# Groups of 16 tiles in eight slots each, multiplied on quarters of the array in a graph layer

## The chip, the cores and the metric

The kernel runs on one core of a Trainium2 chip. Its time is the device time of one execution in microseconds (us). Five engines work side by side, each through its own instructions in order, and meet at semaphores: TensorE (PE) multiplies matrices, VectorE (DVE) and ScalarE (ACT) do elementwise work and sums along a row, GpSimd (POOL) issues the gathers, SyncE (SP) the other transfers.

## What is computed

A graph attention layer with 6250 nodes, 206250 edges sorted by destination, 256 features a node and 128 an edge:

```
h = relu(layernorm(x))
a = leaky_relu(sum(((h @ Wn.T + bn)[src] + edge_attr @ We.T + be) * attn), 0.01)
a = exp(a - segment_max(a, dst)[dst])
a = a / (segment_sum(a, dst)[dst] + 1e-16)
out = x + relu(segment_sum((h @ Wn.T + bn)[src] * a, dst))
```

## The kernel before

**Tiles, slots and groups.** Edges are cut into 1612 tiles of 128, one edge a partition. As they are sorted by destination, a tile touches few nodes in a row; the kernel gives every tile REACH = 7 slots, one for each node from its first on. 18 tiles are a group (TILES), so a group has 126 slots (SLOTS), which fit the 128 rows of an accumulator. There are 90 groups; the last has 10 tiles.

**Two kinds of groups.** In 69 groups the normalized rows h of the source nodes are fetched from a table in HBM: POOL issues one indirect DMA a tile (L646) into `rows`, which holds two groups. These are gathered groups. For the 21 dense groups no rows are fetched. DVE prepares for every tile a one-hot matrix `low_hot` and a weighted one `keyed` (`prepare`, L776 and L778), PE multiplies them (`build`, L997), ACT copies the result into `built` (L1171), and PE multiplies `built` with the whole table in 49 matmuls of 128x126 by 128x257 (`multiply_table`, L1008). Scores of dense sources come by `gather_scores` (L986, matmuls with 49 columns) and `pick_scores` on DVE.

**A gathered group's way.** When the rows have landed, DVE adds the score parts and masks them by slot (`gathered_masked`, first instruction L674). PE transposes the masked scores (`turn_masked`, L957), DVE takes the maximum of each slot (`maximum`), PE spreads it (`spread_maximum`, L963), DVE subtracts it (`shift_down`, L716), and ACT writes the exponentials into `weights` (`exponentials`, L1136), in two halves of 9 tiles. `weights` has 126 columns for each tile, zero but for the tile's own 7, so that the product of tile i with its rows adds to the slots of tile i alone. `multiply` (L975) is a row of 18 matmuls of 128x126 by 128x257 that accumulate in `t_rows_sum`. The 257th column of rows is one and gives the sum of the exponentials. ACT copies the result to `sums` (`keep_sums`).

**Output blocks.** 49 blocks of 128 nodes. A block takes 3 or 4 groups: `block_maximum`, `spread_block` (L1018), `block_choice` (L822, L828), `sum_block` (L1031, one matmul a group), then a transpose (L1039), a product with Wn (L1046) and the store.

**Order.** There is a step k for every gathered group. Each engine's instructions for it are written out by hand, with phase = k mod 3. A dense group is begun over three steps (its scores) and built in the next three: in phase 0 its tiles are prepared and built, 7 of the 49 matmuls follow, and the others fill phases 1 and 2. In every phase PE places part of this work ahead of `sum_block` and `multiply(k)`, and part behind. A block is done in a step when its groups are ready. So three gathered groups and one dense group make a cycle. The waits around the change:

- POOL gathers the first half of group k when the first half of group k-2's product is through, and the second half likewise.
- ACT writes half h of the weights of k when half h of the product k-1 is through.
- PE begins product k when ACT has copied product k-1, and each half when its weights are there.

## Time and profile before

| | |
|---|---|
| median of 3 runs | 1868.55 us (1866.24 to 1869.1) |
| the profiled execution | 1863.83 us |
| its span, first to last instruction | 1861.9 us |
| busy: PE, DVE, POOL, ACT | 85%, 65%, 64%, 28% |
| mean granted clock of TensorE | 0.962 |
| product of gathered tiles (L975) | 554.8 us of PE |
| product with the table (L1008) | 479.9 us of PE |
| gathers (L646) | 1183.6 us of POOL |

A busy share is an average over the span. What limits a stretch is read from what the engines wait for there. PE shows each fp32 matmul as two instructions, so a group's product is 36 of them. The ends of matmuls are modelled and overlap the next start a little; intervals between starts are the safer reading.

### The profile page before, as it was taken

The numbers are of one execution on the slowest core, as the hardware profiler recorded it, in microseconds if no ns is written. First come the engines' busy times: TensorE is split into PE (matmuls) and PEld (weight loads), VectorE is DVE, ScalarE is ACT, GpSimd is POOL, SyncE is SP. The second block draws the span as 40 slices with busy tenths as digits, with TensorE's granted clock in tenths as the row PEclk, the third lists the DMA queues.
The fourth block names the chain that finished last, engine by engine and source line by source line (L and its number), as shares of the span: only waits on it lengthen the run. The fifth ranks groups of instructions, "written<-read, shape, count | busy, mean of one in ns | idle before, by whom it ended". The sixth has DMA issues, their size and how long they took to land.

```text
span 1861.9 us, 25675 instructions
## 1 busy us (share of the span) xinstructions
PE 1574.3 (85%) x7078; PEld 1234.6 (66%) x7078; DVE 1217.7 (65%) x6259; ACT 515.1 (28%) x1178; POOL 1189.2 (64%) x1252
## 2 busy tenths in 40 slices
PE   0166989989899898998989989899898999989985
PEld 0054767767677686776767668676676766867763
DVE  7466576676666767576665766657666586665652
ACT  4111232323323233231331423314223141331210
POOL 1477766566676667666667666666666757666670
PEclk9878999999999999999999999999999999999997
DMA  7765756655666566665666556665566655666550
GB/s 226 218 186 160 203 172 182 175 164 165 188 188 182 144 184 187 180 178 155 176 176 196 163 159 189 193 180 170 155 189 178 192 155 170 184 192 167 153 144 26
DMA packets 315648, 323.29 MB, mean 174 GB/s; under 512 B 38280, under 2 KB 270512, under 8 KB 315504
## 3 DMA queue, kind: packets, MB, share of 16 engines
q0 software_dynamic: 59232, 163.09, 31.5%
q1 hardware_dynamic: 256272, 158.54, 28.9%
q8 instruction: 59, 0.97, 0.2%
q14 instruction: 85, 0.70, 0.1%
HBM read 308.67 MB, written 12.85 MB: 173 GB/s over the span
## 4 chain that ended last, share of the span: by engine, by line
PE 67%; DVE 16%; issue 6%; POOL 4%; DMA 2%; ACT 1%; DVEq 0%; POOLq 0%
PE t_rows_sum L975 26%; PE t_dense_sum L1008 17%; PE t_built L997 9%; PE t_block L1031 5%; PE t_picked L986 4%; POOL rows L646 4%; DVE keyed L778 4%; DMA rows<-row_table,src_idx 2%; PE t_block L1046 2%; DVE block_masked L798 2%; DVE block_max L802 2%; DVE block_masked L789 2%; DVE low_hot L776 2%; PE t_block L1018 1%; DVE block_diag L807 1%
## 5 line engine op out<-in xcount | busy, mean ns | idle before, releaser
L646 POOL DMA_INDIRECT rows<-row_table,src_idx x1234 | 1183.6, 959 | 630.9 <-issue 368.9
L975 PE MATMUL t_rows_sum<-rows,weights 128*126 128x257 f32 (+1 forms) x2468 | 554.8, 383 | 2.2 <-ACT weights L1136 2.2
L975 PEld LDWEIGHTS t_rows_sum<-rows,weights 128*126 128x126 f32 (+1 forms) x2468 | 467.8, 190 | 78.3 <-issue 1.9
L1008 PE MATMUL t_dense_sum<-t_rows,built 128*126 128x257 f32 x2058 | 479.9, 383 | 0.0
L1008 PEld LDWEIGHTS t_dense_sum<-t_rows,built 128*126 128x126 f32 x2058 | 380.4, 190 | 57.6
L658 DVE CUSTOM_DVE_ANT_0 attr<-attr,beside 128x128 f32<-128x128 f32 x1612 | 340.7, 282 | 13.4 <-DMA attr<-in_edge_attr 13.3
L997 PE MATMUL t_built<-keyed,low_hot 128*128 128x343 f32 x756 | 282.7, 503 | 15.4 <-ACT built L1171 7.3
L997 PEld LDWEIGHTS t_built<-keyed,low_hot 128*128 128x128 f32 x756 | 129.6, 202 | 141.8 <-DVE keyed L778 68.4
L1171 ACT COPY built<-t_built 128x343 f32<-128x343 f32 x378 | 177.3, 475 | 155.1 <-PE t_built L997 138.6
L778 DVE TENSOR_TENSOR keyed<-high_pick,beside 128x343 f32<-128x343 f32 x378 | 189.7, 502 | 0.0
L776 DVE TENSOR_SCALAR low_hot<-beside,split 128x128 f32<-128x128 f32 x378 | 131.0, 347 | 46.3 <-PE t_built L997 43.7
L1136 ACT ACTIVATE weights<-masked 128x63 f32<-128x63 f32 x138 | 27.9, 252 | 433.5 <-DVE masked L716 433.5
L658 DVE DVE_READ_ACCUMULATOR2_ANT attr_dot<- 128x1 f32 x1612 | 132.6, 82 | 0.0
L701 DVE TENSOR_REDUCE top<-t_max 126x1 f32<-126x128 f32 x90 | 25.9, 288 | 162.6 <-PE t_max L957 162.6
L1031 PE MATMUL t_block<-sums,choose 126*128 126x257 f32 (+1 forms) x356 | 92.7, 403 | 33.3 <-DVE choose L828 32.6
L1155 ACT COPY sums<-t_rows_sum 126x257 f32<-126x257 f32 (+1 forms) x69 | 25.8, 374 | 306.1 <-PE t_rows_sum L975 306.1
L849 DVE SCALAR_TENSOR_TENSOR gained<-bn_bc,total,t_block 128x256 f32<-128x256 f32 x49 | 23.5, 479 | 132.9 <-PE t_block L1046 127.6
L1031 PEld LDWEIGHTS t_block<-sums,choose 126*128 126x128 f32 (+1 forms) x356 | 67.6, 198 | 57.7 <-issue 39.9
L1202 ACT ACTIVATE mean<-t_block,total 128x256 f32<-128x256 f32 x49 | 23.2, 474 | 287.9 <-DVE total L839 287.9
L957 PE MATMUL t_max<-ident,masked 128*126 128x128 f32 x90 | 27.1, 301 | 79.8 <-DVE masked L687 79.8
L986 PEld LDWEIGHTS t_picked<-t_rows,low_pick 128*128 128x128 f32 x756 | 92.1, 197 | 1.1
L986 PE MATMUL t_picked<-t_rows,low_pick 128*128 128x49 f32 x756 | 92.3, 294 | 0.0
(110 smaller groups left out, 1180.2 us busy)
## 6 DMA issues: line engine op xcount, KB each, us to landing
attr<-in_edge_attr SPq DMA_DIRECT2D x179, 576.0 KB
src_wide<-in_src_rows SPq DMA_DIRECT2D x42, 576.0 KB, 5.2
rows<-row_table,src_idx POOLq DMA_INDIRECT x1234
x_here<-in_x SPq DMA_DIRECT2D x48, 128.0 KB
out<-gained SPq DMA_DIRECT2D x48, 128.0 KB
row_table<-t_rows SPq DMA_DIRECT2D x4, 903.0 KB
t_rows<-in_x SPq DMA_DIRECT2D x4, 896.0 KB, 11.3
row_table<-t_rows SPq DMA_DIRECT2D x2, 1032.0 KB
```

Of the source, the lines that this page charges most:

```text
L646: pool.indirect_dma_start(rows[:, (k % 2) * TILES + i, :], None, table, bass.IndirectOffsetOnAxis(ap=src_idx[:, k % 4, i:i + 1], axis=0)). ...
L658: last = nc.vector.tensor_tensor_reduce(attr[:, s, j, :], attr[:, s, j, :], v_bc, 1.0, 0.0, ALU.mult, ALU.add, attr_dot[:, place, t:t + 1])
L776: nc.vector.tensor_scalar(low_hot[:, s, :], low_iota, split[:, 0, i:i + 1], None, ALU.is_equal)
L778: nc.vector.tensor_tensor(keyed[:, s, :, :], high_pick[:, i, :].unsqueeze(1).to_broadcast([P, REACH, BLOCKS]), w, ALU.mult).then_inc(prepa ...
L789: nc.vector.scalar_tensor_tensor(block_masked[:, 0:r].rearrange("p (t j) -> p t j", j=REACH), base_bc[:, t:t + n].unsqueeze(2).to_broadcas ...
L798: last = nc.vector.scalar_tensor_tensor(block_masked[:, at:at + w], block_masked[:, at:at + w], MASKED, max_row[:, to:to + w], ALU.mult, A ...
L975: mm = pe.matmul(t_sum[0:r, :], weights[:, i * SLOTS:i * SLOTS + r], rows[:, (k % 2) * TILES + i, 0:D + 1], start=(i == 0), stop=(i == n - 1))
L986: mm = pe.matmul(t_picked[:, i * BLOCKS:(i + 1) * BLOCKS], low_pick[:, i * P:(i + 1) * P], t_rows[:, :, SCORE], start=True, stop=True)
L997: pe.matmul(t_built[n % 2][:, 0:REACH * BLOCKS], low_hot[:, n % 3, :], keyed[:, n % 3, :, :].rearrange("p s b -> p (s b)"), start=True, st ...
L1008: mm = pe.matmul(t_dense[0:SLOTS, :], built[:, j, :], t_rows[:, j, 0:D + 1], start=(j == 0), stop=(j == BLOCKS - 1))
L1031: mm = pe.matmul(t_nodes, choose[0:r, i, :], sums[0:r, g % RING, :], start=(i == 0), stop=(i == len(here) - 1))
L1171: nc.scalar.copy(built[:, :, i * REACH:(i + 1) * REACH], t_built[n % 2][:, 0:REACH * BLOCKS].rearrange("p (s b) -> p b s", s=REACH)).then_ ...
```

## The change

A group has 16 tiles, and each tile 8 columns (PITCH) of which 7 are used, so a group fills 128 slots. Four tiles in a row share one quarter of 32 accumulator rows. A tile's weights are now 32 columns (QUARTER), zero but for its own 8, and its matmul is 128x32 by 128x257 into its quarter. The product goes over the tiles so that neighbours in time use different quarters: tiles 0, 4, 8, 12, then 1, 5, 9, 13, and so on. Each quarter has its own accumulation.

The halves are gone from the weights and the product: one exponential instruction for the group, one count for the product, one wait of POOL for a group's 16 gathers. DVE clears the eighth column of each tile in `built` once; the first dense product waits for that. In phase 0, 11 tiles are prepared and built ahead of `multiply` where there were 12, and 5 after it where there were 6.

With 16 tiles a group, there are 101 groups (the last has 12 tiles), 24 of them dense and 77 gathered, with 384 and 1228 tiles (378 and 1234 before). The 49 blocks take 197 group parts, 178 before. `AGAIN_TILES` belongs to a second way of computing for inputs whose edges fall outside the slots, which is not run here.

```diff
-TILES = 18
+TILES = 16
 REACH = 7
-SLOTS = TILES * REACH
+PITCH = 8
+SLOTS = TILES * PITCH
+QUARTER = 32
+ABREAST = P // QUARTER
+DEEP = QUARTER // PITCH
...
-        weights = main_sb("weights", [P, TILES * (SLOTS + REACH)])
+        weights = main_sb("weights", [P, TILES * (QUARTER + PITCH)])
...
                 for k, g in enumerate(plan.gathered):
                     pool.wait_ge(src_in[k % 4], 16 * (k // 4 + 1))
+                    if k >= 2:
+                        pool.wait_ge(multiplied, k - 1)
                     for h in range(2):
-                        if k >= 2:
-                            pool.wait_ge(multiplied, 2 * (k - 2) + h + 1)
                         for i in plan.half(g, h):
...
+                    dve.wait_ge(counted, 7)
+                    empty = built[:].rearrange("p b (t j) -> p b t j", j=PITCH)[:, :, :, REACH:PITCH]
+                    nc.vector.memset(empty, 0.0).then_inc(empty_cleared, 1)
...
                     if phase == 0 and cur is not None:
-                        prepare(cur, range(8, 12))
+                        prepare(cur, range(8, 11))
...
                     g = plan.gathered[k]
-                    n, r = plan.count(g), plan.rows(g)
+                    n = plan.count(g)
                     if k:
                         pe.wait_ge(sums_ready, k)
-                    for h in range(2):
-                        pe.wait_ge(weights_ready, 2 * k + h + 1)
-                        for i in plan.half(g, h):
-                            mm = pe.matmul(t_sum[0:r, :], weights[:, i * SLOTS:i * SLOTS + r],
-                                           rows[:, (k % 2) * TILES + i, 0:D + 1], start=(i == 0), stop=(i == n - 1))
-                        mm.then_inc(multiplied, 1)
+                    pe.wait_ge(weights_ready, k + 1)
+                    for deep in range(DEEP):
+                        for a in range(ABREAST):
+                            i = a * DEEP + deep
+                            if i < n:
+                                at = a * DEEP * (QUARTER + PITCH) + deep * QUARTER
+                                mm = pe.matmul(t_sum[a * QUARTER:(a + 1) * QUARTER, :], weights[:, at:at + QUARTER],
+                                               rows[:, (k % 2) * TILES + i, 0:D + 1], start=(deep == 0),
+                                               stop=(deep == DEEP - 1 or i == n - 1))
+                    mm.then_inc(multiplied, 1)
...
-                    for h in range(2):
-                        here = plan.half(g, h)
-                        if k:
-                            act.wait_ge(multiplied, 2 * (k - 1) + h + 1)
-                        on_diagonal = weights[:].rearrange("p (i k) -> p i k", k=SLOTS + REACH)[:, here[0]:here[-1] + 1, 0:REACH]
-                        nc.scalar.activation(on_diagonal,
-                                             masked[:, q % 2, here[0] * REACH:(here[-1] + 1) * REACH]
-                                             .rearrange("p (t j) -> p t j", j=REACH), ACT.Exp).then_inc(weights_ready, 1)
+                    if k:
+                        act.wait_ge(multiplied, k)
+                    on_diagonal = weights[:].rearrange("p (i k) -> p i k", k=QUARTER + PITCH)[:, 0:n, 0:PITCH]
+                    nc.scalar.activation(on_diagonal, masked[:, q % 2, 0:n * PITCH].rearrange("p (t j) -> p t j", j=PITCH),
+                                         ACT.Exp).then_inc(weights_ready, 1)
```

PE in a step of phase 0, from the spread of the slot maxima on. `t_built` is what `build` makes, `t_rows_sum` the product of the gathered group, `t_block` the output block. Before:

```order
L963 MATMUL t_max<-top_diag,ones 128x126 [waits diag_ready]
L997 MATMUL t_built<-keyed,low_hot 128x343 [waits build_kept,prepared] x6
L1031 MATMUL t_block<-sums,choose 128x257 [waits choice_ready,sums_ready,drop_ready]
L1031 MATMUL t_block<-sums,choose 128x257 [waits choice_ready,sums_ready] x2
L975 MATMUL t_rows_sum<-rows,weights 126x257 [waits weights_ready,sums_ready]
L975 MATMUL t_rows_sum<-rows,weights 126x257 x8
L975 MATMUL t_rows_sum<-rows,weights 126x257 [waits weights_ready]
L975 MATMUL t_rows_sum<-rows,weights 126x257 x8
L1039 MATMUL t_block<-ident,mean 128x128 [waits averaged]
L1039 MATMUL t_block<-ident,mean 128x128
L997 MATMUL t_built<-keyed,low_hot 128x343 [waits build_kept,prepared] x6
```

The same place after the change:

```order
L971 MATMUL t_max<-top_diag,ones 128x128 [waits diag_ready]
L1009 MATMUL t_built<-keyed,low_hot 128x343 [waits build_kept,prepared] x5
L1044 MATMUL t_block<-sums,choose 128x257 [waits choice_ready,sums_ready,drop_ready]
L1044 MATMUL t_block<-sums,choose 128x257 [waits choice_ready,sums_ready] x2
L1044 MATMUL t_block<-sums,choose 128x257 [waits choice_ready,dense_kept]
L986 MATMUL t_rows_sum<-rows,weights 32x257 [waits weights_ready,sums_ready]
L986 MATMUL t_rows_sum<-rows,weights 32x257 x15
L1052 MATMUL t_block<-ident,mean 128x128 [waits averaged]
L1052 MATMUL t_block<-ident,mean 128x128
L1009 MATMUL t_built<-keyed,low_hot 128x343 [waits build_kept,prepared] x5
```

Five builds stand on either side of the product where there were six, and the product is one piece of 16 matmuls with 32 output rows in place of two pieces of 9.

POOL at its third and fourth group of gathers. Before:

```order
L646 DMA rows<-row_table,src_idx 128x258 [waits multiplied,src_in2]
L646 DMA rows<-row_table,src_idx 128x258 x8
L646 DMA rows<-row_table,src_idx 128x258 [waits multiplied]
L646 DMA rows<-row_table,src_idx 128x258 x8
L646 DMA rows<-row_table,src_idx 128x258 [waits multiplied,src_in3]
```

After:

```order
L651 DMA rows<-row_table,src_idx 128x258 [waits multiplied,src_in2]
L651 DMA rows<-row_table,src_idx 128x258 x15
L651 DMA rows<-row_table,src_idx 128x258 [waits multiplied,src_in3]
L651 DMA rows<-row_table,src_idx 128x258 x15
L651 DMA rows<-row_table,src_idx 128x258 [waits multiplied,src_in0]
```

The wait in the middle of a group is gone; the one at its head now asks for the whole product.

## Rows read from the trace of the kernel before

**Rows 1.** The page: busy time of the engines, and the chain that ended last.

```profile
PE 1574.3 (85%) x7078; PEld 1234.6 (66%) x7078; DVE 1217.7 (65%) x6259; ACT 515.1 (28%) x1178; POOL 1189.2 (64%) x1252
...
PE 67%; DVE 16%; issue 6%; POOL 4%; DMA 2%; ACT 1%; DVEq 0%; POOLq 0%
```

**Rows 2.** The page's costliest groups: count | busy us, mean ns | idle before them, its cause.

```profile
L646 POOL DMA_INDIRECT rows<-row_table,src_idx x1234 | 1183.6, 959 | 630.9 <-issue 368.9 <-PE t_rows_sum L975 202.7 <-DMA src_idx<-in_src_cols 59.3
L975 PE MATMUL t_rows_sum<-rows,weights 128*126 128x257 f32 (+1 forms) x2468 | 554.8, 383 | 2.2 <-ACT weights L1136 2.2
L1008 PE MATMUL t_dense_sum<-t_rows,built 128*126 128x257 f32 x2058 | 479.9, 383 | 0.0
```

**Rows 3.** One cycle: length; PE, PEld, DVE, ACT, POOL busy; clock, DMA share, GB/s.

```profile
961.30:1038.22 76.92, 69.66 (x324) 54.73 (x323) 51.96 (x270) 22.56 (x51) 51.84 (x54) 1.00 0.63 178
```

**Rows 4.** PE in order of time: start us, length us, what, count of instructions.

```profile
179.02 7.98 PE L975 MATMUL t_rows_sum<-rows,weights 128*126 128x257 f32 x36
...
801.08 7.98 PE L975 MATMUL t_rows_sum<-rows,weights 128*126 128x257 f32 x36
...
828.67 7.98 PE L975 MATMUL t_rows_sum<-rows,weights 128*126 128x257 f32 x36
...
848.12 7.98 PE L975 MATMUL t_rows_sum<-rows,weights 128*126 128x257 f32 x36
...
878.50 6.67 PE L975 MATMUL t_rows_sum<-rows,weights 128*126 128x257 f32 x30
...
961.30 7.98 PE L975 MATMUL t_rows_sum<-rows,weights 128*126 128x257 f32 x36
969.12 0.38 PE L1039 MATMUL t_block<-ident,mean 128*128 128x128 f32 x2
969.33 4.26 PE L997 MATMUL t_built<-keyed,low_hot 128*128 128x343 f32 x12
...
985.32 7.98 PE L975 MATMUL t_rows_sum<-rows,weights 128*126 128x257 f32 x36
...
996.18 2.13 PE L986 MATMUL t_picked<-t_rows,low_pick 128*128 128x49 f32 x18
998.13 0.29 PE L957 MATMUL t_max<-ident,masked 128*126 128x128 f32 x1
...
1008.03 7.98 PE L975 MATMUL t_rows_sum<-rows,weights 128*126 128x257 f32 x36
...
1038.22 2.12 PE L975 MATMUL t_rows_sum<-rows,weights 128*126 128x257 f32 x9
...
1734.54 7.98 PE L975 MATMUL t_rows_sum<-rows,weights 128*126 128x257 f32 x36
```

**Rows 5.** POOL in order of time: one gather a row, the idle time before it in brackets.

```profile
65.62 1.10 POOL L646 DMA_INDIRECT rows<-row_table,src_idx  x1 [59.30 <-DMA src_idx<-in_src_cols]
...
160.52 0.95 POOL L646 DMA_INDIRECT rows<-row_table,src_idx  x1 [0.30 <-issue]
...
966.12 0.94 POOL L646 DMA_INDIRECT rows<-row_table,src_idx  x1 [9.04 <-PE t_rows_sum L975]
...
987.39 0.95 POOL L646 DMA_INDIRECT rows<-row_table,src_idx  x1 [0.31 <-issue]
...
1819.83 0.94 POOL L646 DMA_INDIRECT rows<-row_table,src_idx  x1 [0.30 <-issue]
```

**Rows 6.** DVE in order of time: first use of rows in three steps, a pick of scores.

```profile
163.40 0.19 DVE L674 TENSOR_TENSOR score_sum<-attr_dot,rows 128x18 f32<-128x18 f32 x1 [2.13 <-issue]
...
944.50 0.18 DVE L674 TENSOR_TENSOR score_sum<-attr_dot,rows 128x18 f32<-128x18 f32 x1
...
992.98 0.19 DVE L674 TENSOR_TENSOR score_sum<-attr_dot,rows 128x18 f32<-128x18 f32 x1 [2.19 <-issue]
...
998.40 0.62 DVE L756 TENSOR_TENSOR picked<-t_picked,high_pick 128x441 f32<-128x441 f32 x1 [4.55 <-PE t_picked L986]
```

More of the change, by code:

```diff
@@ L672, in scores @@
                         else:
[L673 removed]
+                            dve.wait_ge(weights_ready, plan.gathered.index(before) + 1)
                     nc.vector.tensor_tensor(score_sum[:, q % 2, 0:n], attr_dot[:, place, 0:n], from_src, ALU.add
@@ L1079, in _ @@
                         if phase == 0:
-                            build(cur, range(6, 12))
+                            build(cur, range(6, 11))
                         if phase == 1:
@@ L1094, in _ @@
                         if phase == 0:
-                            build(cur, range(12, TILES))
+                            build(cur, range(11, TILES))
                         if phase == 1:
```

54 lines of the change are left out of this document (28 added, 26 removed).

## Prediction

> **What bounds the kernel now.** I read the page's busy line first: TensorE (PE) is busy 85% of the span, VectorE (DVE) 65%, GpSimd (POOL) 64%; the chain that ended last runs through PE for 67% of its length [rows 1]. The table of lines then says on what PE spends itself: 555 us in the product of gathered tiles, L975, 480 us in the dense product, L1008 [rows 2]. The window of one whole cycle of three steps (961.30 to 1038.22) has PE busy 69.7 of 76.9 us [rows 3]. So PE bounds, with some 7 us of waiting in a cycle. POOL is second and nearer than its 64% says: it is not counted busy between two gathers. From 966.12 to 987.39 it issues 17 further gathers, 1.251 us each [rows 5], of which only 0.95 counts. 1234 gathers fill 1544 us, and PE holds it up for another 202.7 us in all [rows 2].
>
> **The unit of the sum.** I count from one start of L975 to the next. Step 3 starts at 179.02, step 63 at 1734.54 [rows 4]: 20 cycles of three steps, 77.8 us each. The shown ones have these intervals (phase 0 to 1, 1 to 2, 2 to 0):
> A, an output block in phase 2: 24.0, 22.7, 30.2. B, a block in phase 1: 27.6, 19.5, 30.4 [rows 4].
> Phase 0 has a block in every cycle.
>
> **The group count.** 1612 tiles make 90 groups of 18 now, 101 of 16 after. Dense groups go from 21 to 24, steps that gather from 69 to 77. Steps 3 to 72 are then 23 cycles where there were 20. A dense product takes 49 matmuls whether a group has 16 or 18 tiles, so 3 more dense groups add 147 matmuls of 0.466 us (479.9/1029, rows 2), 69 us of PE work. This and the further rounds of maxima, copies and sums are inside the intervals, which I multiply by 23 in place of 20.
>
> **m, the new product.** Call m the time of one group's product. Now it is 7.8 us, from 961.30 to the next work at 969.12: 18 tiles, 36 instructions, since the trace shows each fp32 matmul as two (2468 for 1234 tiles) [rows 2, 4]. That is 0.217 us a half, for 257 columns; after, there are 32 halves of 257 columns. The trace of before has no product on a quarter of the array, so m is bounded: below by four abreast, 32 x 0.217 / 4 = 1.7 us; above by none abreast, 32 x 0.217 = 6.9. I take 3.5, for two reasons. First, the two halves of one tile use the same quarter and stand next to each other in the program. If matmuls start in program order, the second half waits for the first, and only then can the next tile's first half start beside it: two abreast, 32 x 0.217 / 2 = 3.5. Second, the nearest row on how fast pairs of load and matmul can follow each other is L986: 18 halves of 49 columns from 996.18 to the next work at 998.13, 0.108 a pair, though 49 columns stream in 0.04 [rows 4]. 32 such pairs are 3.5 us too. (A load of 32 columns may be shorter, hence the lower bound.)
>
> The rows show weight loads under running matmuls: in the shown cycle loads take 54.7 us and matmuls 69.7, together far over its 76.9 [rows 3]. The Trainium skill ("TensorE: Matmul & The Clock Gate", What overlaps and what doesn't) says that loads overlap running matmuls only where they address other rows of the array. All loads here use all rows, and they overlap; the trace disagrees, so I let it weigh little. By the rule the time would be that of the last case under rival 3.
>
> **Each interval by PE and DVE.** From each, 7.8 goes and m comes. 0 to 1 also loses one build (12 halves in 4.1 us at 969.33, so 0.7 a tile) and a pick of two halves (0.2). 1 to 2 loses 0.2. 2 to 0 loses one tile prepared and built, 0.7. That leaves A: 15.3+m, 14.7+m, 21.7+m, and B: 18.9+m, 11.5+m, 21.9+m. With m = 3.5 a cycle is 62.2 (A) and 62.8 (B).
>
> **What is late next: the gathers.** POOL holds two groups of rows, and gathers for step k+2 after step k's product. Now it is let go after half the product, 3.9 us in; after, at the end, m = 3.5 in: the merged wait costs nothing at this m. Then come 0.3 us, 16 x 1.251 = 20.0 us of issues, and the landing: from the last issue's end (160.52+0.95) to DVE's first use at 163.40 it is 1.9 us, from 988.34 to 992.98 it is 4.6 [rows 5, 6]; I take 3.5. From first use to product: phase 0, 944.50 to 961.30, less 0.7, is 16.1 [rows 4, 6]; phase 2, 0.8 for the masking and then 998.40 to 1008.03, is 10.4 (the 4.6 between waits for PE's picks, which come earlier by then) [rows 4, 6]. So two steps by POOL are 39.9+m into phase 0 and 34.2+m into phase 2.
> The longest loop now mixes both. A: 0 to 2 by POOL (37.7), 2 to 0 by PE (25.2): 62.9. B: 0 to 1 by PE (22.4), 1 to 0 by POOL (43.4): 65.8. Half the cycles are of each kind: 64.3.
>
> **Sum.** Start: nothing stalls POOL before step 3, so 8 fewer tiles bring its product from 179.02 to 179.02-10.0-0.7 = 168.3. Cycles: 23 x 64.3 = 1479. End: from the start of step 72, m and 0.3, 43 issue periods for the last 44 tiles (53.8), and what now follows the last issue (1819.83 to the span's end 1861.9, 42.1) less 2 for the shorter last product: 98. Span 1745. The profiled execution was 1863.83 against a span of 1861.9, 1.9 more, so 1747; the median of the runs, 1868.55, lies 4.7 above that execution. I predict 1750 us.
> Things I put at nothing: the memset of the empty columns (one instruction, in step 0, after which DVE waits for rows); 128 in place of 126 columns; one exponential over the group for two over its halves. Both lie on the path to the product with at most 0.1 us a step.
> DVE has 52.0 of the cycle's 76.9 us now [rows 3]; with two tiles fewer a group it has less, and fits in 64.
>
> The rows cannot price a switch between whole-array and quarter products, twice a step. I bound it by 0 and 0.3 us (a lone matmul's record, at 998.13 [rows 4]), so up to 1 us a cycle on PE's intervals, 23 in all. The Trainium skill ("TensorEngine Tiling (Array Packing)", Key Properties) says that a change of tiling mode drains the engine, which speaks against zero. No run here shows it yet.
>
> **Rivals.**
> 1. *Four abreast*, m = 1.7. A is then 59.3 and B 62.2 by the same loops, but POOL's own 48 tiles need 60.1 a cycle, so 61.2 on average: 23 x 61.2 + 168 + 96 = 1672, and 1678 as a median. For it: four separate quarters, no shared output. Against: the order of the halves, and the 0.108. A further limit is POOL alone: 65.62 + 1228 x 1.251 + 42 = 1644. The Trainium skill ("TensorE: Matmul & The Clock Gate", Measured speedup vs the span model) has quarter products start about 4 ns apart; that is this rival, and its 2.38 for three tiles with 512 columns does not say of fp32 pairs.
> 2. *Two and a bit less*: m between 4.5 and 5.7, as loads or switches eat part of it. The loops give cycles of 66.5 to 69.2, the time 1800 to 1865. For it: loads take 0.169 us each now (54.7/323 [rows 3]), which two short streams may not cover. Against: a load now brings 32 columns in place of 126.
> 3. *None abreast*, the change's aim missed; slower. m = 6.9: PE's intervals rule again, A 72.4, B 73.0. 23 x 72.7 + 172 + 104 = 1948, about 1955. For it: the three extra dense groups and eight extra steps are sure, and the 7 us of waiting in a cycle stay. Against: output partitions differ, and nothing in the program ties one quarter to another. The point from which it decides: break-even needs (1861.9-168-99)/23 = 69.3 a cycle, m = (69.3-52.0)/3 = 5.8 us, 0.36 us a tile against 0.434 now. If loads also stopped running beside matmuls, m is 32 x (0.217+0.169) = 12.4, a cycle 89 and the time about 2330; I give that 2 of the 19 in 100.
>
> **Chances.** Forecast (m 3 to 4.5) 45%, four abreast (m under 3) 23%, part 13%, none or worse 19%. The forecast's own range is 1715 to 1795: landing 1.9 or 4.6 moves it by 25 either way, m and the switches by 20. Over all, 1655 to 1855: it leaves out rival 3 and the edges of the other two. Runs tell 0.2% (4 us) apart: faster 0.79, within it 0.02, slower 0.19.
>
> **What would show it.** The product's 32 halves from first start to the next work: 3.5 us (1.7, 6.9). POOL's wait for the product falls from 202.7 to under 130 us; DVE's first use of rows follows POOL's last issue directly in most phase 0 steps. The dense line rises from 480 to about 550 us. I am wrong if DVE's order, not rows or PE, starts the phase 0 step late, or if landings get longer at the higher rate (178 GB/s in the shown cycle [rows 3]).

## The result, and the profile after it

| | before | after |
|---|---|---|
| median of 4 runs, us | 1868.82 (1866.24 to 1874.38) | 1797.3 (1791.1 to 1803.03) |
| ratio, 95% interval | | 0.9613 (0.9574 to 0.9652) |
| profiled execution, us; span | 1863.83; 1861.9 | 1796.32; 1794.5 |
| one cycle of three steps, mean, us | 77.8 | 66.55 |
| one product, start to the next work, us | 7.8 | 1.90 |

The change makes the kernel 3.9% faster. The forecast was 1750 with 1655 to 1855: direction and range hold, the time is 47 us over the forecast. The product took 1.90 us where 3.5 was forecast, and the cycle nevertheless came out 2.2 us slower. These two errors are what the rest is about.

The page of after: busy time, the chain that ended last, then its costliest groups (count | busy us, mean ns | idle before them, its cause).

```profile
PE 1338.3 (75%) x7455; PEld 947.3 (53%) x7455; DVE 1269.8 (71%) x6461; ACT 522.9 (29%) x1185; POOL 1180.7 (66%) x1246
...
PE 36%; DVE 24%; POOL 18%; issue 13%; DMA 3%; ACT 2%; DVEq 0%; POOLq 0%
...
L1021 PE MATMUL t_dense_sum<-t_rows,built 128*128 128x257 f32 x2352 | 555.1, 387 | 0.6 <-issue 0.6
...
L1009 PE MATMUL t_built<-keyed,low_hot 128*128 128x343 f32 x768 | 333.0, 575 | 13.2 <-ACT built L1182 6.2
...
L986 PE MATMUL t_rows_sum<-rows,weights 128*32 128x257 f32 x2456 | 155.8, 395 | 1.5 <-ACT weights L1148 1.5
...
L1052 PE MATMUL t_block<-ident,mean 128*128 128x128 f32 x98 | 25.9, 355 | 107.0 <-ACT mean L1213 107.0
```

Against [rows 1, 2]: the gathered product falls from 554.8 to 155.8 us, the dense one rises from 479.9 to 555.1, and PE ends the chain over 36% of its length, where it was 67%. No engine bounds alone any more; GpSimd's 1228 gathers, one in 1.251 us, would fill 1536 of the 1794.5 us. The last row is the new thing: 98 small matmuls that turn the mean of an output block, and PE is idle for 107.0 us in front of them.

PE in order of time (start, length, what, count, [idle before it and its cause]), one cycle with a block in phase 1 and one with a block in phase 2:

```profile
912.51 1.95 PE L986 MATMUL t_rows_sum<-rows,weights 128*32 128x257 f32 x32
917.93 0.69 PE L1052 MATMUL t_block<-ident,mean 128*128 128x128 f32 x2 [3.47 <-ACT mean L1213]
918.41 4.63 PE L1009 MATMUL t_built<-keyed,low_hot 128*128 128x343 f32 x10
...
938.04 1.95 PE L986 MATMUL t_rows_sum<-rows,weights 128*32 128x257 f32 x32
941.96 0.44 PE L1052 MATMUL t_block<-ident,mean 128*128 128x128 f32 x2 [1.97 <-ACT mean L1213]
942.24 3.21 PE L1021 MATMUL t_dense_sum<-t_rows,built 128*128 128x257 f32 x14
...
953.52 1.96 PE L986 MATMUL t_rows_sum<-rows,weights 128*32 128x257 f32 x32
955.42 0.33 PE L965 MATMUL t_max<-ident,masked 128*128 128x128 f32 x1
...
980.68 1.95 PE L986 MATMUL t_rows_sum<-rows,weights 128*32 128x257 f32 x32
986.10 0.69 PE L1052 MATMUL t_block<-ident,mean 128*128 128x128 f32 x2 [3.47 <-ACT mean L1213]
...
1021.78 1.51 PE L986 MATMUL t_rows_sum<-rows,weights 128*32 128x257 f32 x24
```

Three things are to be seen. The product takes 955.42 - 953.52 = 1.90 us, 0.059 a half. Of the 5.4 us from the phase 0 product (912.51) to the turn (917.93), 3.47 are idle; before, the turn followed its product at once [rows 4, 961.30 and 969.12]. And 10 build halves then take 4.63 us, 0.46 each, where 12 took 4.26, 0.36 each [rows 4]. The windows of the same stretches say why (length; PE, PEld, DVE, ACT, POOL busy; granted clock, DMA share, GB/s):

```profile
918.41:922.88 4.47, 4.47 (x12) 2.42 (x12) 3.19 (x11) 2.15 (x5) 3.25 (x5) 0.71 1.03 289
912.51:1046.40 133.89, 108.47 (x607) 77.91 (x606) 98.48 (x504) 41.05 (x93) 91.76 (x96) 0.94 0.63 181
```

Directly behind the idle 3.47 us the granted clock is 0.71 of full speed, a mixture of the two levels 1.2 and 2.4 GHz; over both cycles it is 0.94, where it was 1.00 in the cycle of [rows 3]. Over steps 3 to 72 it is 0.94 too, and in the kernel before, over its steps 3 to 63, 0.98. So a wait of 3.5 us costs about one more, and it is followed by such a clock nearly every time: in 21 of the 22 steps that wait 3.3 to 3.6 us for the mean, going by the 5 us from the turn on. Behind a wait of 2 us it is so in 3 of 9 steps; at 942.24, above, it is not, and 14 dense halves take their usual 3.21 us.

POOL and DVE, for the landing of gathers and for what DVE has ahead of the mean. First POOL, the last gather of a group, which feeds a phase 0 and a phase 2 step; then DVE in order of time:

```profile
959.66 0.95 POOL L651 DMA_INDIRECT rows<-row_table,src_idx  x1 [0.30 <-issue]
...
1002.23 0.95 POOL L651 DMA_INDIRECT rows<-row_table,src_idx  x1 [0.30 <-issue]
```

```profile
964.89 0.19 DVE L679 TENSOR_TENSOR score_sum<-attr_dot,rows 128x16 f32<-128x16 f32 x1 [2.89 <-issue]
...
980.00 0.28 DVE L663 CUSTOM_DVE_ANT_0 attr<-attr,beside 128x128 f32<-128x128 f32 x1
...
984.99 0.15 DVE L840 TENSOR_SCALAR total<-t_block 128x1 f32<-128x1 f32 x1
...
1007.53 0.19 DVE L679 TENSOR_TENSOR score_sum<-attr_dot,rows 128x16 f32<-128x16 f32 x1
```

DVE comes to the rows 4.3 us after the last issue has ended (960.61 to 964.89 and 1003.18 to 1007.53), for a different reason each time. In phase 0 it has stood idle for 2.89 us and starts as soon as the rows are there: the semaphore event of the last row is at 964.81, so the landing takes 4.2 us where 3.5 was taken. In phase 2 it has not been idle at all: the last row was in at 1004.96, 1.8 us after the issue, and DVE was busy with dot products of the edge attributes (L663) until 1007.53. And between 980.00 and 984.99 DVE works off 24 of these dot products before it takes the block's total (L840), on which ACT's mean and with it PE's turn at 986.10 wait. Before, PE spent those five microseconds in the product of 7.8 us.

### The profile page after: what moved, and what is told of

The parts are those of the page before. It is cut to its first block, busy times and chain, and to the rows that moved or that the text cites. A ratio compares the mean times of both kernels' runs of the same rounds, so it can differ in the third digit from the quotient of the medians.

```text
span 1794.5 us, 26862 instructions
## 1 busy us (share of the span) xinstructions
PE 1338.3 (75%) x7455; PEld 947.3 (53%) x7455; DVE 1269.8 (71%) x6461; ACT 522.9 (29%) x1185; POOL 1180.7 (66%) x1246
## 4 chain that ended last, share of the span: by engine, by line
PE 36%; DVE 24%; POOL 18%; issue 13%; DMA 3%; ACT 2%; DVEq 0%; POOLq 0%
POOL rows L651 18%; PE t_built L1009 12%; PE t_dense_sum L1021 11%; DVE attr L663 6%; DVE keyed L783 4%; PE t_rows_sum L986 3%; DMA rows<-row_table,src_idx 3%; PE t_picked L998 3%; PE t_block L1044 2%; DVE low_hot L781 2%; DVE block_masked L803 2%; DVE block_max L807 2%; DVE choose L833 2%; DVE block_masked L794 1%; PE t_block L1059 1%
## 5 line engine op out<-in xcount | busy, mean ns | idle before, releaser
L1021 PE MATMUL t_dense_sum<-t_rows,built 128*128 128x257 f32 x2352 | 555.1, 387 | 0.6 <-issue 0.6
L1021 PEld LDWEIGHTS t_dense_sum<-t_rows,built 128*128 128x128 f32 x2352 | 442.2, 194 | 68.7 <-issue 7.4
L663 DVE CUSTOM_DVE_ANT_0 attr<-attr,beside 128x128 f32<-128x128 f32 x1612 | 341.4, 283 | 13.4 <-DMA attr<-in_edge_attr 13.3
L1009 PE MATMUL t_built<-keyed,low_hot 128*128 128x343 f32 x768 | 333.0, 575 | 13.2 <-ACT built L1182 6.2
L1009 PEld LDWEIGHTS t_built<-keyed,low_hot 128*128 128x128 f32 x768 | 161.3, 236 | 155.3 <-DVE keyed L783 75.2
L986 PE MATMUL t_rows_sum<-rows,weights 128*32 128x257 f32 x2456 | 155.8, 395 | 1.5 <-ACT weights L1148 1.5
L965 PE MATMUL t_max<-ident,masked 128*128 128x128 f32 (+1 forms) x101 | 33.2, 329 | 141.8 <-DVE masked L692 141.8
L663 DVE DVE_READ_ACCUMULATOR2_ANT attr_dot<- 128x1 f32 x1612 | 134.6, 84 | 0.0
L1044 PE MATMUL t_block<-sums,choose 128*128 128x257 f32 (+1 forms) x394 | 102.7, 406 | 36.2 <-DVE choose L833 35.3
L986 PEld LDWEIGHTS t_rows_sum<-rows,weights 128*32 128x32 f32 x2456 | 74.4, 112 | 70.9 <-issue 31.4
L1044 PEld LDWEIGHTS t_block<-sums,choose 128*128 128x128 f32 (+1 forms) x394 | 76.3, 201 | 63.3 <-issue 41.8
L1052 PE MATMUL t_block<-ident,mean 128*128 128x128 f32 x98 | 25.9, 355 | 107.0 <-ACT mean L1213 107.0
L721 DVE TENSOR_TENSOR masked<-masked,t_max 128x128 f32<-128x128 f32 (+1 forms) x101 | 28.9, 286 | 104.0 <-PE t_max L971 103.9
```

Of the source, the lines that this page charges most:

```text
L663: last = nc.vector.tensor_tensor_reduce(attr[:, s, j, :], attr[:, s, j, :], v_bc, 1.0, 0.0, ALU.mult, ALU.add, attr_dot[:, place, t:t + 1])
L965: pe.transpose(t_maxT[0:n, :], masked[:, q % 2, 0:n], ident[:]).then_inc(maxT_ready, 1)
L986: mm = pe.matmul(t_sum[a * QUARTER:(a + 1) * QUARTER, :], weights[:, at:at + QUARTER], rows[:, (k % 2) * TILES + i, 0:D + 1], start=(deep ...
L1009: pe.matmul(t_built[n % 2][:, 0:REACH * BLOCKS], low_hot[:, n % 3, :], keyed[:, n % 3, :, :].rearrange("p s b -> p (s b)"), start=True, st ...
L1021: mm = pe.matmul(t_dense[0:SLOTS, :], built[:, j, :], t_rows[:, j, 0:D + 1], start=(j == 0), stop=(j == BLOCKS - 1))
L1044: mm = pe.matmul(t_nodes, choose[0:r, i, :], sums[0:r, g % RING, :], start=(i == 0), stop=(i == len(here) - 1))
```

## The experiments

Two questions: what does a product on quarters cost, and what ate the time that its quickness should have saved?

**Group size alone.** The kernel before, with groups of 16 tiles and products on the whole array. Edit against before:

```diff
-TILES = 18
+TILES = 16
-AGAIN_TILES = 12
+AGAIN_TILES = 8
```

> The kernel of before with groups of 16 tiles and nothing else: seven slots a tile, 112 rows, whole-array products in two halves. Theory (the group count alone costs, the quarters alone gain): m, the product of a group, 6.9 us; the cycle of three steps near 72.7 us as worked out for the third rival; time 1930 to 1965 us. Rival (the smaller groups themselves bring the gain, because POOL is let go sooner and each chain of a step is shorter): time under 1868. Dense line 550 us in both.

Measured: 1931.63 us (1929.97 to 1934.51), ratio 1.0331 (1.0296 to 1.0366). Its page, the same two groups:

```profile
L975 PE MATMUL t_rows_sum<-rows,weights 128*112 128x257 f32 x2456 | 555.5, 384 | 1.4 <-ACT weights L1136 1.4
...
L1008 PE MATMUL t_dense_sum<-t_rows,built 128*112 128x257 f32 x2352 | 546.5, 383 | 0.5 <-ACT built L1171 0.5
```

The smaller groups cost 63 us, nearly what the forecast counted for the three more dense groups (69 us of PE, [rows 2]): on this kernel, PE-bound, PE time is nearly time. The run gives the whole price; that it is the price of these dense groups, and not in part of the eight more steps, rests on the dense line, 546.5 us for 479.9. The quarters then gain 134 us (1931.63 to 1797.3), from 400 us less of busy PE in their line.

**The order of the matmuls: one quarter after the other.** Edit against after:

```diff
-                    for deep in range(DEEP):
-                        for a in range(ABREAST):
+                    for a in range(ABREAST):
+                        for deep in range(DEEP):
```

> The changed kernel with the product in tile order 0, 1, 2, ...: four tiles in a row use the same quarter. Theory (the gain comes from neighbours in different quarters, and neighbours in one quarter wait for each other): product 6 to 6.9 us in place of 1.9, time 1900 to 1960 us. Rival (a 128x32 matmul is quick by itself, wherever the next one goes): product stays near 1.9 us and the time near 1797. A rival between, that two halves of one tile can run beside each other: product about 3.5 us, time about 1830.

Measured: 1838.55 us (1835.85 to 1844.01), ratio 0.9834 (0.9798 to 0.987). PE in order of time:

```profile
921.46 0.44 PE L1052 MATMUL t_block<-ident,mean 128*128 128x128 f32 x2 [0.80 <-ACT mean L1213]
921.73 3.63 PE L1009 MATMUL t_built<-keyed,low_hot 128*128 128x343 f32 x10
...
1005.36 4.63 PE L986 MATMUL t_rows_sum<-rows,weights 128*32 128x257 f32 x32
1009.92 3.31 PE L1021 MATMUL t_dense_sum<-t_rows,built 128*128 128x257 f32 x14
```

The product takes 1009.92 - 1005.36 = 4.56 us, 0.143 a half: neither the 0.217 of no overlap nor the 0.059 of after, and between the 3.5 and the 6 us that had been expected for it. So turns over the quarters are what makes the product short, but even neighbours in one quarter are quicker than on the whole array; why, no run tells. The rows show something else, which pointed to the next experiments. This product is 2.7 us longer, yet PE waits for the mean only 0.80 us, the ten build halves take 3.63 again, and the interval from phase 0 to 1 is *shorter* than in after (22.7 against 24.1 on average over steps 6 to 72). A longer product hides the wait that a short one lays bare.

**Two quarters in turn, then the other two.** Edit against after:

```diff
-                    for deep in range(DEEP):
-                        for a in range(ABREAST):
+                    for pair in range(2):
+                        for deep, a in [(deep, 2 * pair + j) for deep in range(DEEP) for j in range(2)]:
```

> The changed kernel with the product in turns over quarters 0 and 1 for eight tiles, then over 2 and 3. Tile order in one quarter gave 4.6 us for 32 halves (0.143 each), turns over four 1.8 (0.056). If halves in different quarters only hide behind each other, two abreast give 0.072 a half, 2.3 us. If four in turn are bound by issue and not by the stream, two give the same 1.8 us. If quarters need more than two to overlap at all, it stays above 3.5 us. Time 1790 to 1815.

**Half the columns.** In this kernel the product covers 128 of the 257 columns from the second group on, so half of the gathered features are left out of the sums:

```diff
-                                mm = pe.matmul(t_sum[a * QUARTER:(a + 1) * QUARTER, :], weights[:, at:at + QUARTER],
-                                               rows[:, (k % 2) * TILES + i, 0:D + 1], start=(deep == 0),
+                                mm = pe.matmul(t_sum[a * QUARTER:(a + 1) * QUARTER, (0 if k == 0 else D + 1 - P):D + 1], weights[:, at:at + QUARTER],
+                                               rows[:, (k % 2) * TILES + i, (0 if k == 0 else D + 1 - P):D + 1], start=(deep == 0),
```

> The changed kernel, but from the second gathered group on the product computes only the last 128 of its 257 columns, so half of the features are left out. It asks what holds a half at 0.056 us in turns over four quarters. Streaming theory: product near half, 0.9 to 1.1 us. Theory of a fixed price for a pair of load and matmul, whatever the columns: it stays at 1.7 to 1.9 us.

Measured, one run each: two quarters 1791.93 us, half the columns 1786.82. PE in order of time, two quarters and then half the columns:

```profile
944.77 2.84 PE L986 MATMUL t_rows_sum<-rows,weights 128*32 128x257 f32 x32
947.54 0.33 PE L965 MATMUL t_max<-ident,masked 128*128 128x128 f32 x1
```

```profile
946.20 1.09 PE L986 MATMUL t_rows_sum<-rows,weights 128*32 128x128 f32 x32
947.22 0.33 PE L965 MATMUL t_max<-ident,masked 128*128 128x128 f32 x1
```

The two quarters in turn take 947.54 - 944.77 = 2.77 us, none of the values that had been expected (2.3, 1.8, or more than 3.5); the time is in the expected range. Half the columns take 947.22 - 946.20 = 1.02 us, as the streaming theory had it. A half takes, by its neighbours: whole array 0.217 us, one quarter again and again 0.143, two in turn 0.087, four in turn 0.059. Of four in turn with half the columns it is 0.032. So the streaming of columns sets most of the product, not a floor for each pair of load and matmul. And a product of 2.77, 1.90 or 1.02 us gives nearly one and the same time: between these lengths it hardly matters any more (one run each of the two new ones).

**The total ahead of the dots.** Edit against after, in DVE's program; it moves block_total to before the attributes' dots in every phase:

```diff
+                    if b is not None:
+                        block_total(b)
                     if k < STEPS:
                         for of, h in plan.dots[k]:
                             dots(of, h)
-                    if b is not None:
-                        block_total(b)
```

> The changed kernel with block_total ahead of DVE's row of dots, nothing else moved. PE now waits 107 us for ACT's mean, which waits for DVE's block_total, which stands behind 24 (or 16) dots. In both theories this wait falls under 20 us. Theory (the dots as a whole were covered by the long product; in phase 0 the next builds wait for prepared tiles behind the same dots): the wait mostly moves to t_built<-keyed, and the time falls by 10 to 45 us, to 1750 to 1787. Rival (the mean's wait is itself the loss): 3.5 us less in each of 24 phase 0 steps and 2 in the 12 phase 1 steps with a block, about 100 us less, under 1710.

Measured: 1827.25 us (1824.43 to 1835.42), ratio 0.9782 (0.975 to 0.9814): 30 us slower than after, a miss. PE in order of time:

```profile
922.91 0.74 PE L1009 MATMUL t_built<-keyed,low_hot 128*128 128x343 f32 x2
927.80 0.94 PE L1009 MATMUL t_built<-keyed,low_hot 128*128 128x343 f32 x1 [4.15 <-DVE keyed L783]
```

PE's wait for the mean is gone (1.2 us in all), but in phase 0 the dots now stand between the total and the last four tiles that DVE prepares for the builds. PE begins to build and runs out of tiles 4.15 us long (97.0 us in all). The five microseconds of dots had only moved from in front of one thing that PE needs to in front of the next. The theory had named this place and yet expected a shorter time. What the trace shows beside the longer one: a wait of 4.15 us in phase 0 in place of 3.47, an interval from phase 0 to 1 of 25.3 us in place of 24.0, and a granted clock of 0.92 in place of 0.94, the last two over steps 3 to 72. No run divides the 30 us among them.

**Total and preparing, both ahead of the dots.** Edit against after:

```diff
+                    if b is not None:
+                        block_total(b)
+                    if phase == 0 and cur is not None:
+                        prepare(cur, range(12, TILES))
                     if k < STEPS:
                         for of, h in plan.dots[k]:
                             dots(of, h)
-                    if b is not None:
-                        block_total(b)
...
-                    if phase == 0 and cur is not None:
-                        prepare(cur, range(12, TILES))
```

> As the run before, with the last four prepared tiles of phase 0 ahead of the dots too. Theory (cover lost over DVE's dots): the interval from product 0 to product 1 falls from 22 to 25.5 us by 3.5 to 4.5, the cycle by about as much, since the gathers for the next phase 0 start when product 1 ends; time 1797 less 24 x 3 to 4, about 1705 to 1735, and 15 or more us under the run before. Rival (POOL's two groups and the landing set the cycle, PE's wait lay beside them): within 10 us of the run before, and both within 20 us of 1797.

Measured: 1734.18 us (1729.28 to 1741.99), ratio 0.9277 (0.9248 to 0.9307), 63 us better than after. PE in order of time, phase 0 with a block, and a dense row of phase 1 that the next but one experiment is compared with:

```profile
873.27 1.95 PE L986 MATMUL t_rows_sum<-rows,weights 128*32 128x257 f32 x32
875.15 0.44 PE L1052 MATMUL t_block<-ident,mean 128*128 128x128 f32 x2
875.43 3.63 PE L1009 MATMUL t_built<-keyed,low_hot 128*128 128x343 f32 x10
...
898.01 3.20 PE L1021 MATMUL t_dense_sum<-t_rows,built 128*128 128x257 f32 x14
```

The turn follows the product at once, and ten build halves are back at 3.63 us. Interval 0 to 1 is 20.7 us (24.1 in after, both over steps 6 to 72), the cycle 63.8 (66.55). The cycle gains less than that interval, since 1 to 2 is now a microsecond longer, 17.4 for 16.3.

**The same order on the kernel before**, to see whether it is good in itself or only because the cover is gone:

```diff
+                    if b is not None:
+                        block_total(b)
+                    if phase == 0 and cur is not None:
+                        prepare(cur, range(14, TILES))
...
-                    if b is not None:
-                        block_total(b)
...
-                    if phase == 0 and cur is not None:
-                        prepare(cur, range(14, TILES))
```

> The kernel of before with the order of e4_prepare_first: block_total and phase 0's last prepared tiles ahead of the dots. Theory (PE's long product of 7.8 us covers the dots, so there is nothing to win): within 10 us of before, or slower, since DVE then waits for PE's sum of the block with the dots behind. Rival (the old order was simply bad, whatever the product): faster by 30 us or more, as the changed kernel gains 63.

Measured: 1916.01 us (1911.95 to 1921.62), ratio 1.0255 (1.0222 to 1.0288). Its waits (us in total, times, longest):

```profile
POOL rows L646 <- PE t_rows_sum L975: 245.0, 52, 11.1
DVE low_hot L776 <- PE t_built L997: 171.0, 45, 7.4
```

The edit that gains 63 us on after costs 49 on before. There the dots were the work that DVE did while PE was in its long product. Placed ahead, the preparing waits for PE to free its buffers (171.0 us), and the dots stand behind it. Together with the product quarter by quarter, which was longer and hid the wait again, this shows the loss of cover as the cause of these 63 us, and not an order that had been poor all along. The new order with nothing but a longer product was not run.

**Only in phase 0, and in phase 1 with half of the dots ahead.** Two variants of the order, against after. First, total and preparing ahead of the dots in phase 0, total behind them in phases 1 and 2; second, in phase 1 the total after the first two rows of dots:

```diff
+                    if b is not None and phase == 0:
+                        block_total(b)
+                    if phase == 0 and cur is not None:
+                        prepare(cur, range(12, TILES))
...
-                    if b is not None:
+                    if b is not None and phase != 0:
                         block_total(b)
```

The second differs from the first by this:

```diff
-                    if k < STEPS:
-                        for of, h in plan.dots[k]:
-                            dots(of, h)
+                    for of, h in (plan.dots[k] if k < STEPS else [])[0:2]:
+                        dots(of, h)
                     if b is not None and phase != 0:
                         block_total(b)
+                    for of, h in (plan.dots[k] if k < STEPS else [])[2:]:
+                        dots(of, h)
```

> The order of e4_prepare_first in phase 0 alone: block_total and the last prepared tiles ahead of the dots there, block_total behind the dots in phases 1 and 2 as in the changed kernel. In e3_total_first DVE stood up to 6.6 us in phase 1 before block_total, waiting for PE's sum of the block, with its dots behind. Theory (ahead of the dots helps only where DVE reaches it after PE's sum; in phase 1 it turns cover into a wait): the interval product 1 to 2 goes back from 17.2 to about 16.3, a cycle loses 0.5 to 1.5 us more, time 1700 to 1725. Rival (the wait of DVE in phase 1 is idle time beside the gathers and costs nothing): 1730 to 1738, as e4.

> As e5, and in phase 1 block_total stands after the first 16 dots, ahead of the last 8. Theory (there PE waits about 2 us for the mean, in half the cycles): up to 1 us less a cycle than e5, 5 to 25 us in all. Rival (the next phase 0 waits for its gathers, which start at product 1, ahead of this place): within 4 us of e5.

Measured: 1755.57 us (1752.5 to 1759.09), ratio 0.938 (0.935 to 0.9411), and 1754.98 (1747.98 to 1763.03), ratio 0.938 (0.9342 to 0.9417). The first is 21 us slower than with the total ahead everywhere, while both accounts had expected it at that time or below. That is a miss of both: the interval from phase 1 to 2 rises from 17.4 to 18.0 us, where the theory had it fall. The second lies within the spread of the first. PE of the first in order of time, phase 1 with a block:

```profile
903.98 1.95 PE L988 MATMUL t_rows_sum<-rows,weights 128*32 128x257 f32 x32
907.90 0.58 PE L1054 MATMUL t_block<-ident,mean 128*128 128x128 f32 x2 [1.97 <-ACT mean L1215]
908.27 4.78 PE L1023 MATMUL t_dense_sum<-t_rows,built 128*128 128x257 f32 x14
```

The windows of that stretch (columns as above), first of this kernel, whole and from the turn on, then of the same work in the one with the total ahead everywhere:

```profile
903.98:912.89 8.91, 6.94 (x49) 5.10 (x49) 4.56 (x38) 1.11 (x3) 4.88 (x6) 0.81 0.91 263
907.90:912.89 4.99, 4.99 (x16) 4.16 (x17) 0.77 (x4) 0.58 (x2) 3.79 (x4) 0.66 1.04 298
```

```profile
895.85:901.05 5.20, 5.20 (x49) 3.87 (x49) 4.99 (x38) 1.18 (x3) 2.05 (x3) 1.00 0.31 57
```

The same 49 matmuls take 8.9 us or 5.2: 1.97 of the difference is the wait for the mean, and the other 1.7 goes with the clock, which is 0.81 over this stretch and 1.00 without the wait. From the turn on it is 0.66, and fourteen dense halves take 4.78 us against 3.20. This is the dear case: of the seven waits of 2 us in this kernel three have a low clock behind them, the other four cost themselves alone.

**No wide loads.** The 512 KB loads of source numbers for the dense groups run while gathers land. Here they are left out after the first dense group (later ones work with its numbers):

```diff
+                    if d:
+                        return
...
-                    act.wait_ge(src_wide_in, 16 * (n + 1))
+                    act.wait_ge(src_wide_in, 16 * min(n + 1, 2))
```

> The changed kernel without the 512 KB broadcast loads of the dense groups' source numbers after the first dense group (their scores are then picked by stale numbers; everything else is kept). The phase 0 step in the changed kernel uses its gathered rows 4.3 to 5.8 us after POOL's last issue, where it is 1.9 when nothing else is loaded. Theory (the landing waits behind these loads): about 2 us after the last issue, and a cycle that waits for the gathers loses 2 to 3.5 us, time 1715 to 1755. Rival (the landing waits behind the loads of edge attributes, or is as long by itself under the gathers' own traffic): 4 us or more still, time within 15 us of 1797.

Measured: 1772.89 us (1766.54 to 1776.86), ratio 0.9473 (0.9438 to 0.9508), 24 us better than after, between the two accounts. By the semaphore events, rows for phase 0 land 3.7 us after the last issue on average (1.8 to 5.3) instead of 4.4 (1.8 to 5.7), and DVE waits for them in 12 cycles instead of 24. The wide loads are thus part of the longer landing. What the rest is (the attributes' loads, the gathers' own traffic) no run separates. In phase 2 of after they land 2.0 us after the last issue on average.

**The product ahead of the block's sum, and work of PE between sum and turn.** PE multiplies first, then sums the block, then builds two tiles (phase 0) or does three dense matmuls (phases 1, 2), and only then turns the mean. DVE has the order of the kernel at 1734.18, with two more tiles prepared before the total. Its edit against that kernel:

```diff
-                        prepare(cur, range(11, 12))
+                        prepare(cur, range(11, 14))
...
-                        prepare(cur, range(12, TILES))
+                        prepare(cur, range(14, TILES))
...
+                    if g is not None:
+                        multiply(k)
...
-                    if g is not None:
-                        multiply(k)
+                    if cur is not None:
+                        if phase == 0:
+                            build(cur, range(11, 13))
+                        if phase == 1:
+                            multiply_table(cur, cut[3], cut[3] + 3)
+                        if phase == 2:
+                            multiply_table(cur, cut[6], cut[6] + 3)
...
-                            build(cur, range(11, TILES))
+                            build(cur, range(13, TILES))
...
-                            multiply_table(cur, cut[3], cut[4])
+                            multiply_table(cur, cut[3] + 3, cut[4])
...
-                            multiply_table(cur, cut[6], cut[7])
+                            multiply_table(cur, cut[6] + 3, cut[7])
```

> e4_prepare_first, with PE's product ahead of the sum of the block in each step, and two builds (phase 0) or three dense matmuls (phases 1, 2) between the sum and turn_block. Theory (the cycle is product, gathers, landing, chain to the product, and sum_block of 1.9 us is on it in phase 0): POOL is let go 1.9 to 3 us sooner in each step with a block; cycle 61 to 62.5, time 1670 to 1710. Rival (what comes late is DVE's work or the landing, not PE's place for the product): within 10 us of 1734.

Measured: 1696.97 us (1689.87 to 1700.27), ratio 0.908 (0.9054 to 0.9105), the best of all and as expected. PE in order of time:

```profile
725.45 1.95 PE L986 MATMUL t_rows_sum<-rows,weights 128*32 128x257 f32 x32
727.33 2.01 PE L1044 MATMUL t_block<-sums,choose 128*128 128x257 f32 x8
729.18 1.32 PE L1009 MATMUL t_built<-keyed,low_hot 128*128 128x343 f32 x4
730.50 0.44 PE L1052 MATMUL t_block<-ident,mean 128*128 128x128 f32 x2
```

The mean is there when the turn comes up, though 3.17 us of other work stand between product and turn now. One of its waits (us in total, times, longest):

```profile
POOL rows L651 <- PE t_rows_sum L986: 32.8, 33, 5.9
```

POOL waits for the product 32.8 us in all (after 158.8, before 202.7), the cycle is 61.9 us, and POOL's 48 gathers alone need 60.1. In these cycles at most 1.8 us are left to win without fewer or cheaper gathers. Three things were moved at once here (the product, the work before the turn, two prepared tiles); which of them brings how much of the 37 us no run separates.

## Why the prediction was right in direction and 47 us low

**Start and end.** Step 3 starts at 168.58 (forecast 168.3); from step 72's start, 1699.15, to the span's end it is 95.4 us (98). Both hold. The whole error lies in the 23 cycles: 66.55 us each for 64.3, which is 52 us, less 2 from start and end: a span of 1794.5 for 1745.

**The group count.** 24 dense groups and 23 cycles, dense line 555.1 us (about 550): holds, and the kernel with only the group size changed shows its price by itself, 63 us.

**m, the step that failed first.** "If matmuls start in program order, the second half waits for the first", hence two abreast and 3.5 us. Measured 1.90 us, near rival 1's 1.7: 0.119 us for both halves of a tile, where the two abreast needed 0.217. The second reason, 0.108 us for each pair of load and matmul, fell with it: pairs follow each other in 0.059 us, and with half the columns in 0.032. The 0.108 had been read from loads of 128 columns, and is no floor for loads of 32. The Trainium skill ("TensorE: Matmul & The Clock Gate", Measured speedup vs the span model) gives 2.38 times for three quarter products of 512 columns; the trace agrees in kind: 0.217 against 0.059 is 3.7 times for four, with fp32 pairs.

**The switches.** Forecast 0 to 0.3 us each. From its first start to the following whole-array matmul the product takes 1.90 us, and four perfectly abreast would take 32 x 0.217 / 4 = 1.74, so at most 0.16 us are left for the way back. On the way in, the eight halves of `sum_block` take 1.83 us up to the product's start (894.02 to 895.85 in the kernel at 1734.18 us), and 1.81 in the kernel before (1006.22 to 1008.03), where the product is whole-array too. The Trainium skill ("TensorEngine Tiling (Array Packing)", Key Properties) says that a change of mode drains the engine; these rows leave 0.02 us for it on the way in and 0.16 on the way back.

**PE's intervals, the step that failed second and cost the time.** "From each, 7.8 goes and m comes": this subtracts the product as if nothing ran under it. With the measured m the loops give 61.4 a cycle, 5.2 less than there was (A is set by POOL's own 60.1, B is 62.6). The two shown cycles divide this up:

- B (912.51 to 980.68, 68.2 us): 0 to 1 took 25.5, the sum had 18.9 + 1.9 = 20.8. Of the 4.7 too much, 3.5 are the wait for the mean and 1.0 the builds at the lower clock. 1 to 0 took 42.6 for 41.8, nearly all of it the landing (4.3 for 3.5).
- A (980.68 to 1046.40, 65.7 us): 0 to 2 took 41.1, the sum had 34.2 + 1.9 = 36.1 by POOL's path. That path did not set it. DVE's first use of the rows (1007.53) is 1.1 us later than in the sum, and what it stood behind are the 24 dots of phase 1 that it does from 1001.88 on without a pause; the rows had been in since 1004.96. So it is in all 23 phase 2 steps from 5 to 71: rows land 1.8 to 3.0 us after the last issue, and DVE comes 0.6 to 6.2 us after that. From first use to product (1021.78) it is 14.3 us where 10.4 was taken. The sum had dropped the wait for PE's picks altogether, as coming earlier by then; of the 4.6 us [rows 6], 1.48 are still there. About 1.4 goes with the clock: behind 2.17 us of waiting for DVE's `block_diag` it is 0.58 (below), from the start of eight dense halves to the block's sum it takes 2.95 us for 2.00 before, and the sum begins in that stretch too. And the output block's sum has five parts here where that step before had four (197 parts over the whole kernel for 178): two halves more in PE's sum (0.45 us), and on DVE maxima over five groups in place of four (about 0.4 us). The forecast had left this out. 2 to 0 took 24.6 for 23.6.

DVE and PE of after in order of time, in that phase 2 step, and the window of the slow stretch:

```profile
1009.88 0.57 DVE L761 TENSOR_TENSOR picked<-t_picked,high_pick 128x392 f32<-128x392 f32 x1 [1.48 <-PE t_picked L998]
```

```profile
1016.10 3.16 PE L1021 MATMUL t_dense_sum<-t_rows,built 128*128 128x257 f32 x8
1019.05 2.80 PE L1044 MATMUL t_block<-sums,choose 128*128 128x257 f32 x10
```

```profile
1016.10:1019.05 2.95, 2.95 (x10) 2.36 (x9) 2.75 (x12) 1.68 (x7) 2.34 (x3) 0.58 0.48 116
```

The same place in the kernel before:

```profile
1004.22 1.90 PE L1008 MATMUL t_dense_sum<-t_rows,built 128*126 128x257 f32 x8
1006.22 1.98 PE L1031 MATMUL t_block<-sums,choose 126*128 126x257 f32 x8
```

So the step that failed is that after the change only rows or PE would set each interval. What set part of them is DVE's order, with its dots now in front of the block's total in phase 0 and of the first use of rows in phase 2, and the slower clock behind PE's waits. Of the 5.2 us a cycle the new order of DVE gives back 2.7. The prediction named this danger in its last line (DVE's order starting a step late, landings getting longer) and gave it no price. It looked for what the product waited for, and not for what other engines did during it. The row for it was there: the turn at 969.12 directly behind a product of 7.8 us [rows 4] says that the mean was ready within 7.8 us, not that it was ready at once.

**POOL's wait** was to fall below 130 us and is 158.8; that this has the same reason is borne out by the orders that follow. With the mean's cover mended it is 82.7 and with the last order 32.8. That DVE's first use of rows waits for them in phase 0 holds, in all 24 cycles; in phase 2 DVE never waits for rows in the cycles.

**Rivals.** Rival 1 had the mechanism of the product right and would have been 119 us low. Rival 2 nearly had the time (1797.3, just under its 1800 to 1865) by a reason that is wrong: m was not between 4.5 and 5.7. Rival 3 is refuted by 1.90. That the forecast came within 47 us is in part luck, two errors of opposite sign: m too long by 1.6, which its loops make 2.9 us a cycle, against 5.2 us a cycle that they did not count. Where only the time is looked at, the mechanism seems half confirmed; the rows show it was not.

## What to carry to other kernels

When an instruction run on the bound engine gets shorter, list what the other engines do during it and what is needed right behind it: the shortened run can cover only its new length. The order of a second engine that was right under a long product can be wrong under a short one (here the same edit: 63 us gained, 49 us lost), so after such a change its queue is to be gone through again, item by item, up to the next thing that the first engine needs. And a wait on TensorE is to be priced with the slower work that can stand behind it: here one more microsecond behind nearly every wait of 3.5 us, and 1.7 more behind some of those of 2 us, nothing behind the others.

## What the runs showed of the hardware that was not expected

- fp32 products on 32 columns of the array overlap four abreast although each is two matmuls into the same quarter: 0.059 us a half against 0.217 on the whole array. In the same quarter one after the other it is 0.143, and in two quarters in turn 0.087.
- Behind 3.47 us of idle PE the granted clock was 0.71 over the next 4.5 us, and a build half took 0.46 us for 0.36; of 22 waits for the mean of 3.3 to 3.6 us in after, 21 had a low clock behind them. Behind 1.97 us it was 0.66 over the next 5.0 us in one case and 1.00 in another; it was low in 3 of 9 in after, and in 3 of 7 in the kernel at 1755.57 us.
- Rows of a gather land 4.4 us on average (1.8 to 5.7) after its issue has ended in phase 0 of after, and 2.0 us (1.8 to 3.0) in phase 2; without the 512 KB loads of source numbers (those of the attributes were still there) it was 3.7 us (1.8 to 5.3) in phase 0.
